# The last layer of a four-layer stack in two passes: local attention first, then one stream of 256 top-k tiles

## What was changed

The loop over batches of layer 3 keeps only the local attention with its projections and the normalisation of the next batch. All four batches run through it first. Then `top_layer` runs one unrolled stream of 256 top-k tiles. Index `i` counts tiles, `p` is the batch, `c` the tile in the batch. Beside the tiles of batch `p`, at fixed places `c`, stand the output projection, normalisation and feed-forward of batch `p-1` and the normalisation and cross projections of batch `p+1`. Consecutive tiles are now four heads of one 128-query block, and a product step covers four tiles: 16 matmuls of 128 columns, four at a time on different column groups of `O`. Transposes use one PSUM bank instead of two; the second bank and `A[0]` serve the placed work. Scores are issued two tiles ahead and wait for the first exponential of the bank's last tile instead of the second. Queries and keys have two buffers, values too, and keys are stored once instead of masked twice.

```diff
+        sets = [(stk[:, 0:4 * N]..., stk[:, 4 * N:6 * N]...),
+                (W[:, 20 * U:24 * U]..., stk[:, 6 * N:8 * N]...)]
...
 # TensorE, loop over batches
                         qkv(L, b, 0, xnT)
                         attention(L, b, ATT[L][0])
...
                         project_out(L, b, 0)
                         ln(L, b, 1)
-                        ln_read(L, b, 1)
-                        pe.wait_ge(cx_loaded.handle, cx_loaded.at(L, b, 1))
-                        qkv(L, b, 1, cxT)
-                        attention(L, b, ATT[L][1])
-                        project_out(L, b, 1)
-                        ln(L, b, lns[L] - 1)
-                        ln_read(L, b, lns[L] - 1)
-                        ffn(L, b)
+                if L == 3:
+                    top_layer(TOP)
...
 # TensorE, top_layer
+                def scores(i):
+                    p, g, t, r = i // TILES, i % TILES // 16, i % 16 // G, i % G
+                    if i >= NS:
+                        pe.wait_ge(s_free.handle, s_free.before(L, i - NS + 1))
...
+                    mm(S[i % NS][:, :], q[rows(r), g, t * P:(t + 1) * P], k[rows(r), g // 2, :], start=True, stop=True)
...
+                def transposes(j):
+                    pe.wait_ge(pn_ready.handle, pn_ready.before(L, j + 1))
+                    if j:
+                        pe.wait_ge(pT_act.handle, pT_act.before(L, j))
+                    for k in range(NT):
+                        x = pe.transpose(T[0][:, k * P:(k + 1) * P], pn[:, j % 3, k * P:(k + 1) * P], ident[:, :])
...
+                def products(m):
...
+                    for k in range(NT):
+                        for r in range(G):
+                            x = mm(O[rows(r), t * P:(t + 1) * P], vzs[p % 2][:, k, head(G * (g % 4) + r), :], hT[:, (G * m + r) % 8, k * P:(k + 1) * P],
+                                   start=k == 0, stop=k == NT - 1)
...
+                def filler(p, c):
+                    if p >= 1:
+                        if c == 8:
+                            attended(p - 1)
+                        if c in (10, 11):
+                            project_out(p - 1, c - 10)
+                        if c == 15:
...
+                            ln_turn(ffn_ln(p - 1))
+                        if 17 <= c < 33:
+                            up(p - 1, c - 17)
+                        if 34 <= c < 42:
+                            down(p - 1, (c - 34) // 2, c % 2)
+                    if p + 1 < B:
+                        if c == 46:
...
+                            ln_turn(query_ln(p + 1))
+                        if c in (48, 49):
+                            queries(p + 1, c - 48)
+                        if c in (50, 51):
+                            keys(p + 1, c - 50)
+                        if c in (52, 53):
+                            values(p + 1, c - 52)
...
+                for i in range(44 - TILES, (B + 1) * TILES):
+                    p, c = i // TILES, i % TILES
+                    if 0 <= i + LEAD < B * TILES:
+                        scores(i + LEAD)
+                    if 0 <= i - LAG < B * TILES:
+                        transposes(i - LAG)
+                    if i >= 8 and i % G == 0 and (i - 8) // G < B * 16:
+                        products((i - 8) // G)
+                    if i >= 22 and (i - 22) % 16 == 0 and (i - 22) // 16 < B * G:
+                        tokens((i - 22) // 16)
+                    filler(p, c)
...
 # VectorE, top_layer: the same order of work, tile(i) and then its own part of the placed work
+                        if c in (11, 12):
+                            projected(p - 1, c - 11)
+                        if c == 13:
+                            stats(p - 1)
+                        if c == 14:
+                            applied(ffn_ln(p - 1), p - 1)
...
+                            if c == 17 + 4 * (j // 2) + 3 + j % 2:
+                                gated(p - 1, j)
+                            if c == 36 + 2 * t:
+                                ffn_added(p - 1, t)
...
 # ScalarE, top_layer
+                    act.activation(probs[:, i % 2, :], S[i % NS][:, :], ACT.Exp, ...).then_inc(s_free.handle, 1)
+                    act.wait_ge(rest_ready.handle, rest_ready.before(L, i + 1))
+                    act.activation(probs2[:, i % 2, :], rest[:, 1, i % 2, :], ACT.Exp, ...).then_inc(exp_ready.handle, 1)
...
+                    act.activation(hT[:, j % 8, :], T[0][:, :], ACT.Copy).then_inc(pT_act.handle, 1)
```

More of the change, by code:

```diff
@@ L73 @@
 SMAX = max(w["end"] for w in SCOLS)
+SCOLS.append(SCOLS[3])
+BCOLS.append(BCOLS[3])
 LAYERS = 4
@@ L81, with __init__ @@
 FFN_AT = {3: 0, 4: 1, 7: 2, 8: 3}
-EPS = [1e-5, 1e-5, 1e-6, 1e-6]
+EPS = [1e-5, 1e-5, 1e-6, 1e-6, 1e-6]
+TOP = 4
+TILES = NT * H
+LEAD = 2
 class Progress:
-    def __init__(self, handle, per, pre=(0, 0, 0, 0), start=0, unit=1):
+    def __init__(self, handle, per, pre=(0, 0, 0, 0, 0), start=0, unit=1):
         self.handle, self.per, self.pre, self.start, self.unit = handle, per, pre, start, unit
@@ L219, in four_layers, with prog @@
         VB = [O, S[0]]
-        def prog(name, per, pre=(0, 0, 0, 0), start=0, unit=1):
+        def prog(name, per, pre=(0, 0, 0, 0, 0), start=0, unit=1):
             return Progress(sem(name), per, pre, start, unit)
[L224 to L232, removed]
+        tiles = [2 * 64, 4, 2 * 64, H, TILES]
+        soft = [2 * 64, 0, 2 * 64, 0, 0]
+        other = [0, 4, 0, H, TILES]
+        atts = [2, 0, 2, 1, 1]
+        lns = [3, 1, 4, 1, 2]
+        loaded = prog("loaded", [0] * 5, [3] * 4 + [0], unit=16)
+        w_loaded = prog("w_loaded", [0] * 5, [1] * 4 + [0], unit=16)
+        w_rest = prog("w_rest", [0] * 5, [1] * 4 + [0], unit=16)
         first_in = sem("first_in")
@@ L236, in four_layers @@
         cond_ready = sem("cond_ready")
[L237 to L254, removed]
@@ L266, in four_layers @@
-        v_ready = prog("v_ready", [0, NT, 4, 4])
+        condB_ready = prog("condB_ready", [0] * 5, [1 if g else 0 for g in GATE] + [0])
+        prep_psum = prog("prep_psum", [0] * 5, [1 + (B if g else 0) for g in GATE] + [0])
+        prep_read = prog("prep_read", [0] * 5, [1 + (B if g else 0) for g in GATE] + [0])
+        modc_ready = prog("modc_ready", [0, 1, 0, 1, 0], [1] * 4 + [0])
+        cx_loaded = prog("cx_loaded", [1, 1, 1, 0, 1], unit=16)
+        cx_used = prog("cx_used", [1, 1, 1, 0, 1], start=1)
@@ new lines, in four_layers @@
+        stats_ready = prog("stats_ready", [NT * n for n in lns], [0, NT, 0, NT, 0])
+        rstd_ready = prog("rstd_ready", lns, [0, 1, 0, 1, 0])
+        xn_ready = prog("xn_ready", [NT * n for n in lns], [0, NT, 0, NT, 0])
+        xT_psum = prog("xT_psum", lns, [0, 1, 0, 1, 0])
+        xT_dve = prog("xT_dve", lns, [0, 1, 0, 1, 0])
+        xT_act = prog("xT_act", lns, [0, 1, 0, 1, 0])
+        q_psum = prog("q_psum", [4, 0, 4, 2, 2])
+        k_psum = prog("k_psum", [4, 0, 4, 2, 2])
+        q_raw = prog("q_raw", [4, 0, 0, 0, 0])
@@ new lines, in four_layers @@
+        k_raw = prog("k_raw", [4, 0, 0, 0, 0])
+        q_turn = prog("q_turn", [4, 0, 0, 0, 0])
+        k_turn = prog("k_turn", [4, 0, 0, 0, 0])
+        q_cos = prog("q_cos", [4, 0, 0, 0, 0])
+        k_cos = prog("k_cos", [4, 0, 0, 0, 0])
+        q_sin = prog("q_sin", [4, 0, 0, 0, 0])
+        k_sin = prog("k_sin", [4, 0, 0, 0, 0])
+        q_roped = prog("q_roped", [4, 0, 0, 0, 0])
+        k_roped = prog("k_roped", [4, 0, 0, 0, 0])
+        q_ready = prog("q_ready", [8, 0, 8, 4, 4])
+        k_ready = prog("k_ready", [8, 0, 8, 4, 2])
@@ new lines, in four_layers @@
+        hid_ready = prog("hid_ready", [NH, 0, NH, 0, NH])
+        gelu_ready = prog("gelu_ready", [1, 0, 1, 0, 0])
+        sil_ready = prog("sil_ready", [0, 0, 0, 0, NH])
+        ffn_psum = prog("ffn_psum", [NT, 0, NT, 0, NT])
+        ffn_read = prog("ffn_read", [NT, 0, NT, 0, NT], start=1)
+        qk1_psum = prog("qk1_psum", [0, 2 * KC, 0, 0, 0])
+        qk1_ready = prog("qk1_ready", [0, 2 * KC, 0, 0, 0])
+        rl_psum = prog("rl_psum", [0, 1, 0, 0, 0])
+        rl_shift = prog("rl_shift", [0, 1, 0, 0, 0])
@@ new lines, in four_layers @@
+        rl_exp = prog("rl_exp", [0, 1, 0, 0, 0])
+        eh_psum = prog("eh_psum", [0, E * NR + KC, 0, 0, 0])
+        eh_ready = prog("eh_ready", [0, E * NR + KC, 0, 0, 0])
+        eo_psum = prog("eo_psum", [0, (E + 1) * NT, 0, 0, 0])
+        eo_read = prog("eo_read", [0, (E + 1) * NT, 0, 0, 0])
+        gate_ready = prog("gate_ready", [0, NT, 0, 0, 0])
+        roT_psum = prog("roT_psum", [0, 1, 0, 0, 0])
+        roT_ready = prog("roT_ready", [0, 1, 0, 0, 0])
+        x_done = prog("x_done", [1, 1, 1, 0, 1])
@@ L326, in n_ev @@
         def n_ev(L, variant, j):
-            return variant != "topk" and j % 2 == 0
+            return j % 2 == 0
         def evs(variant, j):
-            return (0, j) if variant == "topk" else ((j + 1) // 2, j // 2)
+            return (j + 1) // 2, j // 2
         def att(v, n, t0=0, n0=0, h0=0, d0=0, a0=0):
```

(200 more changed lines are left out.)

351 lines of the change are left out of this document (212 added, 139 removed).

## The program it belongs to

```python
m = silu(mod) @ w_ada + b_ada                    # shifts, scales and gates, nine of them
h = _ln(x) * (1 + sc_msa) + sh_msa
h = _self_attn(h, w_qkv, b_qkv, w_so, b_so)      # windows of 128, rolled by 64
x = x + h * g_msa
h = _ln(x) * (1 + sc_mca) + sh_mca
h = _topk_cross_attn(h, context, w_q, b_q, w_kv, b_kv, w_co, b_co)
x = x + h * g_mca
h = _ln(x) * (1 + sc_mlp) + sh_mlp
u = h @ w_m1 + b_m1                              # 256 -> 2 x 1024
x = x + ((silu(a) * b) @ w_m2 + b_m2) * g_mlp    # a, b the halves of u

# in _topk_cross_attn, per batch and head: 512 queries, 512 keys
scores = q @ k.T / sqrt(D)
top_s, top_i = top_k(scores, 16)
o = softmax(top_s) @ v[top_i]
```

## Baseline

| | |
|---|---|
| median of 3 (lowest to highest) | 3967.45 us (3962.54 to 3972.3) |
| the profiled execution | 3970.86 us, span 3969.2 us |
| TensorE matmul busy | 3522.9 us, 89% |
| VectorE busy | 2055.2 us, 52% |
| ScalarE busy | 1555.8 us, 39% |
| GpSimd busy | 488.6 us, 12% |
| granted TensorE clock, mean | 0.921 |

### Its profile

The page is one execution under the profiler, slowest core; times in us unless marked ns, Lnnn a source line. Parts: engine busy times, 40 slices in busy tenths (PEclk is TensorE's granted clock), DMA queues, the critical chain, the costliest instruction groups (busy, mean ns, idle before and its releaser), DMA issues.

```text
span 3969.2 us, 44167 instructions
## 1 busy us (share of the span) xinstructions
PE 3522.9 (89%) x14896; PEld 1700.4 (43%) x14896; DVE 2055.2 (52%) x4535; ACT 1555.8 (39%) x2619; POOL 488.6 (12%) x452
## 2 busy tenths in 40 slices
PE   7899889997899997999899997889889988989898
PEld 4333434334555554343434434643363355336334
DVE  3556444551222223565455651369548935974794
ACT  1544444443111111444444443146325623642462
POOL 1000000000000000000000000024203401430341
PEclk8999999997899997999999998789988987999899
DMA  2000000001100001000000001100000000000000
GB/s 88 6 6 1 1 1 6 1 1 40 63 6 5 0 8 70 1 6 6 1 1 6 1 1 45 54 6 1 1 7 6 1 7 6 1 1 7 1 1 6
DMA packets 11450, 46.87 MB, mean 12 GB/s; under 512 B 1376, under 2 KB 5728, under 8 KB 9568
## 3 DMA queue, kind: packets, MB, share of 16 engines
q1 hardware_dynamic: 10656, 42.00, 2.9%
q0 software_dynamic: 576, 2.10, 0.2%
HBM read 42.00 MB, written 2.10 MB: 11 GB/s over the span
## 4 chain that ended last, share of the span: by engine, by line
PE 76%; DVE 9%; ACT 8%; issue 6%; DMA 1%; POOL 0%; DVEq 0%; ACTq 0%; SPq 0%; POOLq 0%; another core or an unknown queue 0%
PE S L1030 13%; PE O L1044 6%; PE A L1403 5%; PE S L1285 4%; PE T L1325 4%; ACT pT L664 3%; PE A L1361 3%; PE A L1007 3%; DVE tmp L1793 2%; PE T L1413 2%; PE S L1007 2%; PE S L1282 2%; PE A L1305 2%; PE S L948 2%; PE T L1141 2%
## 5 line engine op out<-in xcount | busy, mean ns | idle before, releaser
L664 ACT ACTIVATE pT<-S 128x512 f32<-128x512 f32 x1024 | 558.6, 596 | 936.3 <-PE S L1030 935.1
L1608 DVE TENSOR_REDUCE negmax<-S 128x1 f32<-128x512 f32 x512 | 353.4, 690 | 726.3 <-PE A L1007 578.1
L1030 PE MATMUL S<-stk 32*128 32x512 f32 x1024 | 352.2, 658 | 46.2 <-ACT pT L664 44.5
L1030 PE MATMUL S<-W 32*128 32x512 f32 x1024 | 348.0, 658 | 49.3 <-ACT pT L664 47.8
L556 POOL TENSOR_TENSOR pn<-probs 128x512 f32<-128x512 f32 x256 | 325.1, 1270 | 439.1 <-ACT probs L819 439.1
L1608 DVE TENSOR_REDUCE negmax<-A 128x1 f32<-128x512 f32 x512 | 348.4, 680 | 2.6 <-PE A L1007 2.3
L1285 PE MATMUL S<-stk 32*128 32x512 f32 x512 | 311.2, 692 | 18.6 <-ACT stk L625 10.0
L1007 PE MATMUL S<-stk 32*128 32x512 f32 x512 | 311.5, 690 | 11.3 <-DVE negmax L1608 4.3
L1007 PE MATMUL A<-stk 32*128 32x512 f32 x512 | 313.6, 694 | 0.0
L1007 PE MATMUL S<-W 32*128 32x512 f32 x512 | 294.7, 656 | 5.3 <-issue 4.1
L1007 PE MATMUL A<-W 32*128 32x512 f32 x512 | 295.8, 658 | 0.0
(11 more groups left out here) (294 smaller groups left out, 5547.4 us busy)
## 6 DMA issues: line engine op xcount, KB each, us to landing
W<-in_w SPq DMA_DIRECT2D x4, 2048.0 KB, 12.7
cx<-in_ctxT SPq DMA_DIRECT2D x12, 512.0 KB, 3.7
W<-in_w SPq DMA_DIRECT2D x1, 4358.0 KB, 14.6
W<-in_w SPq DMA_DIRECT2D x1, 3328.0 KB, 16.6
stk<-in_pw SPq DMA_DIRECT2D x2, 1536.0 KB, 6.7
W<-in_w SPq DMA_DIRECT2D x1, 3072.0 KB, 15.0
stk<-in_pw SPq DMA_DIRECT2D x1, 2304.0 KB, 8.3
x_all<-in_x SPq DMA_DIRECT2D x4, 512.0 KB, 14.4
```

Source lines behind the costliest of these rows:

```text
L664: act.activation(hT[:, i % 8, :], S[i % 2][:, :], ACT.Exp, scale=QSC).then_inc(exp_ready.handle, 1)
L1030: mm(S[i % 2][:, :], k[rows(r), g, t * P:(t + 1) * P], q[rows(r), g, :], start=True, stop=True).then_inc(second_psum.handle, 1)
L1608: dve.tensor_reduce(negmax[:, gg % 2, t, row:row + 1], F[i % 2][:, :], AX.X, ALU.max, negate=True).then_inc(max_ready.handle, 1)
```

## A guess before measuring

VectorE's 2.7 us a tile was taken as the floor; stream 20 + 190 + 231 + 231 + 218 + 75 = 965 us, with the local pass 1306 against about 1436, plus 15 for waits: 3850 us, range 3805 to 3900.

## Timing with the edit

Run time went down by 0.66%.

The kernel after the change takes 3939.34 us (median of 10 runs, 3935.2 to 3957.53) beside 3968.32 us for the kernel before on the same chip: a ratio of 0.9934, 95% interval 0.9921 to 0.9948. By that ratio it is faster by 0.66%, about 26 us (29 by the two medians), where 117 were forecast. The profiled execution has a span of 3939.9 us.

The account below looks back on a forecast made before the run.

Parts of the forecast that it names:

- the four batches in the forecast: Stream of top-k tiles: batches of 190, 231, 231 and 218 us, before 75 us of bare feed-forward at the end.
- the price of a tile there: Stream: some 32 tiles with matmuls beside them about 4 us, a few with residual additions or statistics 4 to 5, rest 2.75.
- The packed product matmuls: Stream: product matmuls on different column groups overlap, taking 0.3 to 0.4 us a tile instead of 1.05.
- TensorE needs about 2.1 us a tile and VectorE's 2.7 is the floor: Stream tiles: with the new product form TensorE needs about 2.1 us a tile, so VectorE's 2.7 sets the least time.
- the rest 2.75: Stream: tiles without placed matmuls, residual additions or statistics beside them take 2.75 us each.
- The rival named ahead: Stream: 128-column products don't overlap and placed pieces make TensorE wait, 5.5 us in 50 tiles a batch; about 4010 us; slower 0.07.
- the forecast had 231: Stream: a full batch with placed work takes 231 us, against 271 before.
- the local pass: Local attention of all four batches, ahead of the stream: costs what it did, about 4 x 85 us.
- The 15 us that the forecast added for waits: Whole changed last layer: 15 us added on top of 1306 us for waits between engines.

## Looking back

### Why the prediction was wrong

The forecast was 3850 us, 3805 to 3900; it came out at 3939.34. The direction was right, the size was not: of 117 us about 26 arrived. The miss lies in the stream of top-k tiles, which took 955.1 us from the start of its first tile to the start of its last, where the four batches in the forecast had 870. The step that failed is the price of a tile there, "about 4 us" with matmuls beside it and 2.75 without, worked out with TensorE at full clock and with no term for ScalarE.

**What held.** The time saved comes from where it was sought: projections and feed-forward, serial stages before, now run beside tiles, and a full batch takes 252 to 256 us instead of 271 in the loop. The packed product matmuls cost 0.39 us a tile as estimated (0.3 to 0.4), against 1.05. With both losses below countered, by transposes done twice in the tiles with nothing beside them ("bare" below) and identity in place of silu, the stream took 878.6 us, near the 870 of the forecast, though in an execution of 3859.94 us, 9 us under the median.

**The larger of the two losses that the runs priced was not in the sum at all: ScalarE's tables.** The forecast counted TensorE and VectorE in the tiles with feed-forward and had no term for ScalarE. In the change each pair of silus stands between exponentials, so ScalarE loads a function table before and after it: 24 loads of 1.283 us in the stream, where the last layer before had 8. In program order TensorE waits for the silu, 2.69 us each time, and VectorE for TensorE. With identity in the silu's place, so without the loads, the kernel took 3893.92 us, 0.9807 of before against 0.9934: about 50 us by these ratios (0.0127 x 3968), 43.8 us in the stream. That is more than the 30.8 us of the loads, and most of it is not time in which TensorE stood still for them. Its pauses before the up projections fell from 32.2 to 15.2 us, its idle time in the whole stream by 12.8 us; the other 31.0 of the 43.8 us are TensorE busy for a shorter time with the same matmuls. Eight tiles with feed-forward went from 40.7 us at a granted clock of 0.83 to 32.1 us at 1.00, though the loads in them are only 5.1 us. At 1.00 a tile took 4.0 us, as forecast; with the loads it took 5.1. The Trainium skill, ScalarE: Activation LUTs, section "What ACT_TABLE_LOAD costs", gives 1283 ns a load, and the trace agrees; it adds 1380 ns of drain, which the trace does not show: the load starts 0.02 us after the activation before it ends, and the next one starts 0.01 us after the load.

**The other loss, and a step that failed by its size: "TensorE needs about 2.1 us a tile and VectorE's 2.7 is the floor", "the rest 2.75".** That took TensorE at full clock throughout. Before the change the tile stage gave TensorE about as much work as VectorE, and the clock was 0.94. With the products packed, VectorE set the pace at 2.65 us a tile and left TensorE 4.59 us of work in 5.30; in the next two tiles the clock fell from 1.00 to 0.50, and at 1.2 GHz a tile takes TensorE about 3.7 us: the eight bare tiles at the start of a batch took 29.9 us instead of some 22, with TensorE busy throughout. Putting the product matmuls one after the other again, in bare tiles alone, made the kernel faster, 3913.42 us (0.986 of before), and those eight tiles took 23.2 us at 0.78. That is 28 us in the stream, and probably not the whole of this loss, since the clock was not fully back. That TensorE's clock sets the time there is shown so; what in the bare tiles lowers it, the idle time or the kind of matmul, no run separates. The Trainium skill, TensorE: Matmul & The Clock Gate, section "A second HAM failure mode: psum-queue depth-cycling", tells of a kernel whose clock swings because TensorE idles briefly and often between groups of matmuls. The trace agrees as far as the fall goes, which came with 0.7 and then 1.0 us of idle time in 5.3; the swing upward is another matter, told below.

**The rival named ahead** (products that don't overlap, and every placed piece making TensorE wait in order, 5.5 us in 50 tiles of a batch, about 4010 us) was half right: they overlapped, but the ordered wait on ScalarE is real, though for 12 pauses in the stream and not for 50 tiles a batch. Its own sum does not come out either: 50 tiles at 5.5 us and 14 at 2.75 are 313 us a batch where the forecast had 231, which over three batches leads nearer to 4100 us than to 4010.

**A smaller miss: the local pass** (windowed attention with its projections, all four batches ahead of the stream). It was taken at 85 us a batch and took 87 to 92, by the distance of the same matmul from batch to batch. The 15 us that the forecast added for waits happen to cover most of that; they were not meant for it. Here the projections at its start took 16.04 us at clock 0.81; before the change, right behind the feed-forward, they took 13.04 at 1.00. The windows of both, first the kernel after, then the kernel before:

```profile
2794.86:2810.90 16.04, 13.60 (x33) 6.98 (x33) 0.00 (x0) 8.03 (x11) 2.56 (x2) 0.81 0.00 0
```

```profile
2888.46:2901.50 13.04, 10.66 (x32) 5.91 (x32) 0.83 (x2) 6.88 (x10) 3.54 (x3) 1.00 0.12 41
```

That is 3.0 us of the difference. It is read from the traces; no run isolates it.

**The main cause.** The gain of overlapping the stages is there, but most of it is spent again, on a TensorE that runs the stream at a mean clock of 0.75, where the sum had its work at full clock. Two things that the sum left out account for most of it: changing ScalarE's function tables between exponentials and silu (44 to 50 us with the pauses that it adds), and tiles with nothing beside them, in which the clock fell to 0.50 (28 us or more). With identity for silu and the products unpacked in bare tiles the kernel took 3870.97 us, 0.9758 [0.974, 0.9776] of before; the stream was 70.6 us shorter, and 68.0 us of that are TensorE busy for a shorter time with as many matmuls, at a mean clock of 0.86.

### What to carry to other kernels

When work of one stage is placed between tiles of another, count every engine that serves it, and see which functions ScalarE will alternate between: a pair of table loads takes ScalarE 2.6 us here, and the 12 pairs cost the stream 43.8 us, 3.7 a pair. Making TensorE's work shorter than its neighbour's is no sure gain: here the packed products saved 0.66 us a tile, and where nothing stood beside them a tile then took 3.7 us at half clock, where VectorE needs 2.65. So price a stream at both clock levels, and look for the granted clock of a stretch that resembles the new one, not that of the old one. A placed piece that waits for another engine holds up the matmuls behind it, 2.69 us each time here; whether it would cost less in another place no run tried.

### What the runs showed that was not expected

At half clock TensorE stayed there while busy without a gap: 0.50 with 5.29 of 5.29 us, and 29.88 of 29.88 in the next eight tiles. In the tile stage before the change, where it started at 0.50 too, the clock rose at about the time that the unpacked 512-column products began; that they are the reason is not shown. Windows of the kernel before, the first products at 3012.6 us:

```profile
2999.80:3011.88 12.08, 11.82 (x24) 4.45 (x23) 10.87 (x30) 7.23 (x13) 5.46 (x5) 0.50 0.00 0
3011.88:3024.05 12.17, 11.67 (x33) 3.45 (x31) 10.80 (x29) 6.75 (x13) 4.69 (x5) 0.89 0.01 3
3024.05:3035.18 11.13, 10.65 (x33) 3.39 (x33) 10.78 (x30) 7.14 (x13) 5.07 (x5) 1.00 0.00 0
```

So a busy share near 100% in the records is no sign that the full clock will be granted, and the same sums in another order kept it higher. Doing each transpose twice in the bare tiles, with the same result, raised the stream's mean clock from 0.75 to 0.85 and shortened it by 15 us, but that is an execution of 3926.3 us; the median, 3945.96 us, is no shorter than after the change, 3939.34. The clock was not held in every bare stretch: the first eight tiles of a batch took 27.2 us at 0.69 in batches 1 and 2 and 21.6 at 0.92 in batch 3. Why they differ stays open.
